# Group 6 of the first attention: order of ScalarE and VectorE changed, ffn weight scaling split over two engines

## The edit

The change takes group 6 out of the loops of both engines and writes it out:

- ScalarE: the copy of the k rows of group 7 and the rounding of v7 stand ahead of the exponentials of group 6. The kT copy stands ahead of the q copy. The rounding of o5 stands behind both, and the copy of the weight scales (`wrow_set`) behind that.
- VectorE: `bias_and_max(6)` stands ahead of the low part of q7.
- The scaling of the ffn weights is two pieces on ScalarE (after the rounding of o6) and two on VectorE, as plain products. The rounding adds and subtracts the constant in one instruction, and stands behind `normalise(7)`, where it stood ahead of `bias_and_max(7)`.

```diff
             evac_probs(0)
             hi(("q", 2))
             hi(("v", 2))
-            for g in range(1, G - 1):
+            for g in range(1, G - 2):
                 if g > 1:
                     attn_hi(g - 1)
                 exps(g)
...
                 hi(("o", g - 1))
                 evac_q(g + 1)
                 evac_kT(g + 1)
-                if g == G - 2:
-                    act.wait_ge(wrow_t, 1)
-                    copy(wrow_sb[:, :], pT[0:DC, 0:P], wrow_set)
-                hi(("k", g + 2) if g < G - 2 else ("wkv", 0))
+                hi(("k", g + 2))
                 evac_v(g + 1)
                 evac_probs(g)
                 evac_qT(g + 1)
-                if g < G - 2:
-                    hi(("q", g + 2))
+                hi(("q", g + 2))
+                if g < G - 3:
                     hi(("v", g + 2))
-                else:
-                    hi(("o", G - 2))
+            attn_hi(G - 3)
+            evac_k(G - 1)
+            hi(("v", G - 1))
+            exps(G - 2)
+            evac_kT(G - 1)
+            evac_q(G - 1)
+            hi(("o", G - 3))
+            act.wait_ge(wrow_t, 1)
+            copy(wrow_sb[:, :], pT[0:DC, 0:P], wrow_set)
+            hi(("wkv", 0))
+            evac_v(G - 1)
+            evac_probs(G - 2)
+            evac_qT(G - 1)
+            hi(("o", G - 2))
+            act.wait_ge(winv_done, 1)
+            for c in range(2):
+                act.activation(ffn_raw[:, c, :], ffn_raw[:, c, :], ACT.Copy, scale=winv[:, c:c + 1])\
+                    .then_inc(ffn_scaled, 1)
             attn_hi(G - 2)
             exps(G - 1)
             act.wait_ge(kv_done, 1)
...
                 dve.wait_ge(a_hi, g + 1)
                 sub_hi(aT[g % 2][1][:, :, :], pA[:, :].rearrange("p (u n) -> p u n", u=GH), aT[g % 2][0][:, :, :], a_lo)
 
-            ffn_raw = spare[:, :].rearrange("p (c n) -> p c n", c=DC)
-
             def ffn_scales():
                 dve.wait_ge(ffn_in, 16)
                 for c in range(DC):
...
                 dve.wait_ge(chain, links[0])
                 dve.tensor_scalar(wscale[:, :], winv[:, :], 1.0 / QMAX, TINY, ALU.mult, ALU.max).then_inc(wscale_done, 1)
                 dve.wait_ge(wscale_done, 1)
-                link(dve.reciprocal(winv[:, :], wscale[:, :]))
+                dve.reciprocal(winv[:, :], wscale[:, :]).then_inc(winv_done, 1)
 
             def scale_ffn():
-                for c in range(DC):
-                    links[0] += 1
-                    dve.tensor_scalar(ffn_raw[:, c, :], ffn_raw[:, c, :], winv[:, c:c + 1], ROUND, ALU.mult, ALU.add)\
-                        .then_inc(chain, 1)
+                dve.wait_ge(winv_done, 1)
+                for c in range(2, DC):
+                    dve.tensor_scalar(ffn_raw[:, c, :], ffn_raw[:, c, :], winv[:, c:c + 1], None, ALU.mult)\
+                        .then_inc(ffn_scaled, 1)
 
             def round_ffn():
-                dve.wait_ge(chain, links[0])
-                dve.tensor_scalar(ffn8[:, :, :], ffn_raw, ROUND, None, ALU.subtract).then_inc(w_rounded, 1)
+                dve.wait_ge(ffn_scaled, DC)
+                dve.tensor_scalar(ffn8[:, :, :], ffn_raw, ROUND, ROUND, ALU.add, ALU.subtract).then_inc(w_rounded, 1)
 
             split(("q", 1))
             bias_and_max(0)
...
             split(("o", 0))
             split(("k", 3))
             split(("q", 3))
-            for g in range(2, G - 1):
+            for g in range(2, G - 2):
                 bias_and_max(g)
                 attn_lo(g - 1)
                 split(("v", g + 1))
                 normalise(g)
                 split(("o", g - 1))
-                if g == G - 3:
-                    ffn_scales()
-                if g < G - 2:
+                if g < G - 3:
                     split(("k", g + 2))
                     split(("q", g + 2))
+                else:
+                    ffn_scales()
+                    split(("k", G - 1))
+            bias_and_max(G - 2)
+            split(("q", G - 1))
+            attn_lo(G - 3)
+            split(("v", G - 1))
+            normalise(G - 2)
+            split(("o", G - 3))
             split(("wkv", 0))
             scale_ffn()
-            round_ffn()
             bias_and_max(G - 1)
             attn_lo(G - 2)
             split(("o", G - 2))
             normalise(G - 1)
+            round_ffn()
             dve.wait_ge(k1_hi, 1)
             sub_hi(k1[1][:, :, :], pQ[:, 0:2 * P].rearrange("p (r n) -> p r n", r=2), k1[0][:, :, :], k1_lo)
             lo_o7(0)
```

More of the change, by code:

```diff
@@ L173, in build_program @@
         SC = [pS, pT, pK]
+        ffn_raw = spare[:, :].rearrange("p (c n) -> p c n", c=DC)
         XQT, X2T, Q1, Q1T, O1T, X3T, X4 = (pV, pT), (pX, pA), (pK, pT), (pX, pA), (pS, pT, pS), (pS, pT), (pX, pA)
@@ L206, in build_program @@
         w_rounded, wscale_done, ffn_in = sem("w_rounded"), sem("wscale_done"), sem("ffn_in")
+        winv_done, ffn_scaled = sem("winv_done"), sem("ffn_scaled")
         ffn_t, ffn_t_out, wsb_in = sem("ffn_t"), sem("ffn_t_out"), sem("wsb_in")
```

## What the kernel has to compute

```python
def _L0_xattn_ref(hidden_states, key_value_states, attention_mask, position_bias, ...):  # 32 heads of 128
    x = _rmsnorm(hidden_states, ln_weight)
    h_q = x @ w_q.T; h_k = key_value_states @ w_k.T; h_v = key_value_states @ w_v.T
    score = einsum('bqhd,bkhd->bhqk', h_q, h_k) + position_bias
    score = softmax(where(mask, score, -inf))
    return hidden_states + einsum('bhqk,bkhd->bqhd', score, h_v) @ w_out.T
def _L0_ffn_ref(input_act, weight):                     # weight 512 x 512
    w_scale = max(abs(weight), axis=-1) / 127
    w_q = round(weight / w_scale).astype(int8)
    a_scale = max(abs(input_act), axis=-1) / 127
    x_q = round(input_act / a_scale).astype(int8)
    return ((x_q @ w_q.T) * a_scale * w_scale).astype(float16)
x = x + _L0_xattn_ref(_layernorm(x), ctx, mask, ...)
x = x + _L0_ffn_ref(_layernorm(x), L0_ffn_weight)
x = x + _L1_xattn_ref(_layernorm(x), ctx, ctx, ...)     # 32 query heads of 16, 8 key heads
x = x + _L1_ffn_ref(_layernorm(x), ...)                 # 512 x 512 with a LoRA term
```

## Where the time went without the edit

| what | value |
| --- | --- |
| time, median of 2 runs | 174.79 us (174.64 to 174.94) |
| the profiled execution's own time | 174.02 us |
| its span on the slowest core, 4 | 172.3 us (cores 171.2 to 172.3) |
| granted TensorE clock, mean of each core | 0.990 to 1.000 |
| busy: TensorE, VectorE, ScalarE, GpSimd | 96%, 83%, 75%, 29% |

### Its profile

One profiled execution on the slowest core, in us unless ns is written; L12 is line 12 of the kernel. 1 busy time (PEld: TensorE's weight loads), 2 busy tenths in 40 slices (PEclk: granted clock), 3 DMA queues, 4 the chain that ended last, 5 costly groups with the idle time before them and its releaser, 6 DMA issues.

```text
span 172.3 us, 2634 instructions; the slowest of 8 cores (171.2 to 172.3 us)
## 1 busy us (share of the span) xinstructions
PE 165.4 (96%) x915; PEld 134.5 (78%) x915; DVE 142.6 (83%) x187; ACT 129.4 (75%) x245; POOL 49.5 (29%) x58
## 2 busy tenths in 40 slices
PE   5999999799999999999999999999999999999993
PEld 2557888687788888888888888888887585799983
DVE  0949889978999989989988999999888775978363
ACT  2158998999977996996996996897878267995110
POOL 2720030200300300300300030130025679989840
PEclk9999999999999999999999999999999999999699
DMA  5799999999999999999999999999694000000001
GB/s 133 214 333 331 319 364 334 345 327 354 351 341 348 354 327 335 361 285 308 316 346 350 346 326 336 314 360 316 159 372 168 0 0 0 0 6 2 0 0 61
DMA packets 8838, 42.39 MB, mean 246 GB/s; under 512 B 1141, under 2 KB 2425, under 8 KB 4218
## 3 DMA queue, kind: packets, MB, share of 16 engines
q1 hardware_dynamic: 8826, 42.23, 73.4%
HBM read 41.96 MB, written 0.26 MB: 245 GB/s over the span
## 4 chain that ended last, share of the span: by engine, by line
PE 67%; DMA 16%; DVE 9%; ACT 4%; issue 2%; SPq 1%; DVEq 0%; ACTq 0%
DMA raw<-in_w 16%; PE pY L690 9%; PE pK L690 8%; PE pV L690 8%; PE pQ L690 8%; DVE w_lo L1130 6%; PE pA L769 3%; PE pS L754 3%; PE pX L1035 3%; PE pX L733 3%; PE pY L894 2%; ACT w_hi L475 2%; PE pQ L1018 1%; PE pT L733 1%; PE pV L1018 1%
## 5 line engine op out<-in xcount | busy, mean ns | idle before, releaser
L1130 DVE TENSOR_TENSOR w_lo<-raw,w_hi 128x512 fp32r<-128x512 f32 (+2 forms) x53 | 80.0, 1550 | 7.8 <-ACT w_hi L475 7.7
L475 ACT ACTIVATE w_hi<-raw 128x512 fp32r<-128x512 f32 (+2 forms) x61 | 69.6, 1181 | 9.5 <-DMA raw<-in_w 9.4
L402 POOL TENSOR_TENSOR pb<-pb,mb 128x512 f32<-128x512 f32 x8 | 12.8, 1601 | 90.8 <-DMA pb<-in_pos_bias 90.8
L514 ACT ACTIVATE Pr<-S,nmax 128x128 f32<-128x128 f32 x32 | 12.4, 391 | 5.6 <-DVE nmax L1200 5.6
L801 PE MATMUL pV<-identb 128*128 128x512 bf16 x20 | 8.2, 579 | 1.9 <-POOL identb L354 1.9
L394 POOL TENSOR_TENSOR w_lo<-raw,w_hi 128x512 fp32r<-128x512 f32 x8 | 9.9, 1272 | 0.0
L754 PE MATMUL pS<-kT,qT 128*128 128x128 f32 x64 | 8.4, 275 | 0.0
L690 PE MATMUL pY<-w_lo,aT_hi 128*128 128x512 f32 x28 | 7.9, 403 | 0.4 <-DVE w_lo L1130 0.3
L754 PEld LDWEIGHTS pS<-kT,qT 128*128 128x128 f32 x64 | 8.0, 192 | 0.3
L690 PE MATMUL pY<-w_hi,aT_hi 128*128 128x512 f32 x28 | 8.1, 411 | 0.0
L1205 DVE SCALAR_TENSOR_TENSOR Pr<-Pr,seen,rsum 128x512 f32<-128x512 f32 x8 | 7.7, 958 | 0.3
(11 more groups left out here) (330 smaller groups left out, 399.1 us busy)
## 6 DMA issues: line engine op xcount, KB each, us to landing
raw<-in_w SPq DMA_DIRECT2D x32, 1024.0 KB, 10.7
pb<-in_pos_bias SPq DMA_DIRECT2D x8, 256.0 KB, 12.4
spare<-in_ffn_w SPq DMA_DIRECT2D x1, 1024.0 KB, 12.7
raw<-in_wq SPq DMA_DIRECT2D x1, 1024.0 KB, 9.3
raw<-in_wo SPq DMA_DIRECT2D x1, 1024.0 KB, 6.6
raw<-in_w1T SPq DMA_DIRECT2D x1, 1024.0 KB, 9.6
raw<-in_wkv SPq DMA_DIRECT2D x1, 512.0 KB, 12.1
y<-in_x SPq DMA_DIRECT2D x1, 256.0 KB, 2.9
```

Of the source, the lines that this page charges most:

```text
L402: pool.tensor_tensor(bias, bias, mb[:, :].unsqueeze(1).to_broadcast([P, GH, P]), ALU.add)\
L475: act.activation(dst, src, ACT.Copy).then_inc(said, 1)
L514: act.activation(Pr[:, i, :], S[:, i, :], ACT.Exp, bias=nmax[:, i:i + 1], accum_out=ssum[:, i:i + 1]).then_inc(exp_done, 1)
L1130: dve.tensor_tensor(dst, src, hi.bitcast(F32), ALU.subtract).then_inc(said, 1)
```

## On the chip

The kernel now needs 0.99% more time.

| | before | after |
| --- | --- | --- |
| time, median | 174.92 us (173.73 to 175.34, 11 runs) | 176.55 us (175.62 to 177.51, 12 runs) |
| ratio | 1 | 1.0099 (95% interval 1.0071 to 1.0127) |
| the profiled execution's own time | 174.02 us | 177.46 us |
| its span on the slowest core | 172.3 us (core 4) | 175.5 us (core 3) |
| TensorE, start of projection q7 to start of the last output | 18.47 or 18.48 us on every core | 20.05 to 20.09 us |

A forecast was written before the change was run, and what follows sets the result against it. The prediction took TensorE's nearly unbroken chain from 47 to 121 us as the bound, VectorE and ScalarE having only to be in time. Its sum was 174.8 + 0.9 + 0.4 = 176.1 us, range 174.9 to 177.3.

The forecast's parts named there:

- second stop: TensorE waits before the ffn transposes for the rounded ffn weights, now rounded behind the normalising: 0.4 us more.
- first stop: TensorE waits about 0.9 us before transposing group 6's probabilities, for ScalarE's small copy of the weight scales (116.85 against 115.96).
- Off the path: VectorE around groups 6 and 7: scaling taken off (0.8 us) and rounding moved (1.2 us) leave attention 6's end at 121.4.
- ScalarE's two pieces fit: ScalarE before 121.43 us: its two ffn scaling pieces fit the 2.06 us that it was idle.
- The rival: Late ScalarE also delays qT's copy, attention rows and late weight loads: three stops of about 1 us, 178.6 us; chance 0.06.

## Afterwards

### Why the prediction was right

The kernel before took 174.9 us, the changed one 176.55 (ratio 1.0099, 1.0071 to 1.0127). Predicted were 176.1 us, 174.9 to 177.3, from two stops of TensorE. Below, q7, k7 and v7 are the projections of group 7 and their weights, o5 and o6 those of outputs 5 and 6, and the stretch is TensorE's time from the start of q7 to the start of the first attention's last output: 18.48 us before, 20.07 after.

**The main cause.** ScalarE works its list in order, and the change puts its copy of group 7's k rows, which has to wait for projection k7, ahead of v7's rounding, which has nothing to wait for but its weights. ScalarE stood idle for 3.06 us there, and then had 6.6 us of work before the small copy of the weight scales that TensorE awaits. TensorE, which before had no stop in this stretch, stood still for 0.89 or 0.90 us on all eight cores. With v7's rounding ahead of the k copy, nothing else changed, 0.67 us of the stretch came back; with the copy of the scales ahead of o5's rounding as well, 0.96 us of 1.59 on six cores. Of what is left, 0.47 us are the second stop and some 0.15 a late copy of qT at the scores of group 7. The new order on VectorE was tried in no run alone; with both swaps made, no more than these 0.15 us can be its cost on those six cores.

**The first stop: mechanism and size right.** The prediction added up ScalarE's list from the end of k7 and got a stop of 0.9 us; 0.89 was measured. It also put the stop at the place of the small copy. That is where it shows, but that place is not its cause: with this copy alone moved ahead, only 0.30 us came back, and TensorE was late for output 5 and for the scores of group 7 instead.

**The second stop: right.** The rounding of the ffn weights behind the normalising of group 7 was forecast to hold up the ffn transposes by 0.4 us. TensorE waited 0.38 us, and with the ffn part alone on the old kernel the stretch was 0.47 us longer.

**The term that was too small: what a stop costs beyond its wait.** The sum took 0.9 + 0.4 = 1.3 us. The stretch grew by 1.59. The prediction measured the late copy against 115.96 us, which is where the record of v7's projection ends; the transposes of the probabilities had started at 115.80, 0.16 us ahead of that. From start to start they moved by 1.06 us (7.10 us after q7 instead of 6.04) for a wait of 0.89. The four behind the stop took 0.49 us to the next start where 0.44 was usual, which makes 1.12. The second stop moved the ffn transposes by 0.55 us for a wait of 0.38, of which 0.07 came back behind them. The Trainium skill (TensorE: Matmul & The Clock Gate, "Step-by-step: what each phase is for") says that in a stream of matmuls the drain of one overlaps the fill of the next, and its "Single matmul latency" puts the constant part of a single matmul's latency at about 166 ns at full clock. An estimate by that figure is some 0.17 us more than its wait for each stop; the trace agrees, with 1.06 - 0.89 = 0.17 at the first stop, and 0.55 - 0.38 = 0.17 at the second. The waits count from the ends of matmuls, which the profile models, so this is no test of its own; the starts, and with them the 1.06 and 0.55 us, don't hang on it.

**"Off the path" was right for the old order only.** The prediction said that taking work off VectorE there brings nothing, as attention 6 decides what follows. With the ffn part alone nothing was gained. But in the new order VectorE has no such slack: o5's rounding on ScalarE comes late, VectorE waits 1.1 us for it, and with scaling and rounding back in their old place the stretch was 20.61 us instead of 20.07. The ffn part thus costs 0.47 us with the old order and gives 0.54 with the new one, which the prediction had not looked at. That its time did not suffer is because the change makes both parts at once.

**ScalarE's two pieces fit, but barely.** They took 1.32 us and left 0.34 us of idle time before the attention rows, of the 2.06 before; the prediction's room of 2.06 us left out that ScalarE's list is later here than TensorE's (o6's rounding starts 9.34 us after q7 instead of 7.69, attention 6 11.72 instead of 10.59). With v7's rounding ahead of the k copy and the copy of the scales ahead of o5's rounding, o6's weights landed late on two cores; there the two pieces no longer fitted, and these cores lost 0.3 and 0.6 us more.

**The rival** was that a late ScalarE also brings the copy of qT, the attention rows and the weight loads behind need, with three further stops of about 1 us and 178.6 us. It did not come: the highest of 12 runs was 177.51, and no stop but the two was found. Its time is also no sum of its terms, since three stops of 1 us on 174.8 give 177.8, and on 176.1 they give 179.1. But the late copy of qT is real: where the copy of the scales alone was moved ahead, the scores of group 7 waited 0.26 us for it.

### What to carry to other kernels

On an engine that works its list in order, an instruction that waits holds up all behind it that could run. Before moving one, write down what it waits for and when that ends, add up the list from there to the next thing that the busiest engine awaits, and go on adding at each further wait: 1.8 us of gained ScalarE time gave only 0.67 us here. Count a stop of a streaming TensorE from start to start, and not by its wait alone: both stops here moved the stream by 0.17 us more than the wait. And measure parts of a change on both sides: the ffn part was a loss of 0.47 us alone and a gain of 0.54 us with the other part.

### What the runs showed of the hardware

The 128x512 normalising on VectorE took 0.75 us in six of the eight groups on core 4 of the kernel before, and 1.57 us at 112.56 us, while GpSimd added the mask from 111.54 to 113.58 us. On core 3 after the change it ran at 116.47, past GpSimd's addition, in 0.75 us. The Trainium skill (GPSIMD Engine Reference, "1. Specifications") lists SBUF interfaces that GpSimd shares with VectorE, with contention for VectorE instructions that have two SBUF inputs. The traces agree, and they show which of the two pays: the one that clearly starts second. The addition took 1.28 us where it started first (at 31.26 us on this core), and 2.04 us here, where it started during a low part on VectorE (110.15 to 112.43 us, the 2.28 us of an undisturbed one). The normalising then started during the addition and took 0.82 us longer. A low part that starts second is not spared either. On core 3 of the kernel before one started 0.51 us after the addition (110.55 to 111.85 us), and took 2.94 us instead of 2.28:

```profile
111.06 2.94 DVE L1130 TENSOR_TENSOR w_lo<-raw,w_hi 128x2048 fp32r<-128x2048 f32 x1
```

GpSimd's spans in the profile are rough; VectorE's excess of 0.66 and 0.82 us doesn't depend on them.

Some cores lose about 1.3 us at the very end, in either kernel: from the last output to the end core 3 after took 44.01 us and core 0 42.71. Before, it was core 4 with 44.07 us, against 42.72 on core 0. The views by stretches of core 3 and core 4 after (stretch, busy time and instructions of each engine, granted clock, DMA share, GB/s):

```profile
161.00:164.00 3.00, 3.00 (x27) 2.92 (x27) 1.79 (x5) 0.66 (x3) 3.00 (x4) 1.00 0.01 3
164.00:167.00 3.00, 3.00 (x16) 3.00 (x16) 1.08 (x4) 0.56 (x2) 2.31 (x2) 0.50 0.00 0
```

```profile
161.00:164.00 3.00, 3.00 (x28) 2.87 (x26) 1.43 (x5) 0.28 (x1) 3.00 (x3) 1.00 0.00 0
164.00:167.00 3.00, 3.00 (x24) 2.61 (x23) 1.50 (x6) 0.28 (x1) 1.93 (x3) 1.00 0.00 0
```

From 164 to 167 us core 3 was granted 0.50, the lower level of 1.2 GHz, and did 16 matmuls where core 4 did 24 at 2.4 GHz. TensorE had been busy all of the 3 us ahead of that, but so it was on core 4, whose clock stayed up; what picks the core is open. Most executions of either kernel have one to three cores with a mean clock of 0.99, and the slowest core is mostly one of them, so this lies on the time of both kernels; the difference of the stretch, 1.59 us, holds nothing of it.
